# Expert stage: where GpSimd's queue issues the gathers of the experts' rows

## The chip, the cores and the metric

The kernel runs on one core of a Trainium2 chip. Times are device microseconds (us) of that core: the median of 3 runs, 1241.98 us before the change (1241.65 to 1244.17). The profile is of one further execution, taken by the hardware profiler.

The engines are named as in the profile: PE is TensorE, DVE is VectorE, ACT is ScalarE, POOL is GpSimd, SP is SyncE.

## The reference

128 images are cut into 143 patches of 16x16x3 and projected to 128 numbers each; a class row in front and 32 text rows behind make 176 rows an image, 22528 rows in all. Then an attention layer, and then the layer that this case is about. Cut to what matters:

```python
x_flat = x.reshape(N, Dd)                       # 22528 rows of 128, layer-normed
probs = jax.nn.softmax(x_flat @ Wr, axis=0)     # per expert over all rows
vals, idx = jax.lax.top_k(probs.T, C)           # 8 experts, 1024 rows each
selected = x_flat[idx]
h = jax.nn.gelu(jnp.einsum('ecd,edf->ecf', selected, W1) + b1[:, None, :], approximate=False)
out_e = jnp.einsum('ecf,efd->ecd', h, W2) + b2[:, None, :]      # F = 512
weighted = vals[..., None] * out_e
output = jnp.zeros_like(x_flat).at[idx.reshape(-1)].add(weighted.reshape(-1, Dd))
```

A row may be chosen by several experts, and then their results add up. The output is the sum of this and of the rows that went in.

## The kernel before, in words

Each engine has a program of its own, written out by hand, and they meet in semaphores. There is no scheduler: what stands first in an engine's program is issued first.

The kernel has three stages. The image loop (64 pairs of images) writes the rows before the expert layer to `out` and their normed form to a scratch tensor in HBM, `xm_dram`. Then the eight thresholds of the top-k are searched, and for each expert the numbers of its 1024 rows are found (`row`, by `lookup` on TensorE and `find_rows` on VectorE; experts 0 to 3 ahead of the expert stage, 4 to 7 within it). Then comes the expert stage. For expert e:

- GpSimd's queue issues `gather(e)` (L1334): 8 indirect DMAs of 128 rows of 512 bytes each (64 KB) from `xm_dram` into `g`, a part of the tile `xs` with room for RING = 3 experts. It waits for the row numbers (`b_ro`), and from expert 3 on for TensorE to have turned the expert whose place it takes (`c_t`).
- TensorE turns the rows (`turn_gathered`, L684: 8 transposes by the identity, into banks 0 and 1), after it has waited for the gather (`c_g`). ScalarE copies them to `gT` (L876). TensorE makes the val logits (`val_logits`, L692), ScalarE their exp (L879). VectorE splits rows and weights into two halves of precision (`split_inputs`).
- The expert is worked on in two halves of 512 rows, numbered n = 2e and n = 2e + 1. For each TensorE makes `expert_up(n)` (L353 to L355, 12 matmuls of 512 columns), ScalarE the gelu (L890), TensorE `expert_down(n)` (L717, 16 matmuls of 128 columns in the program, which the trace lists as 32), and VectorE adds the bias and weighs (`weigh(n)`, L1262 and L1267) into `y`, a part of the tile `lg_y` with room for 4 halves.
- GpSimd's queue issues `add_rows(n)` (L1344): 4 indirect DMAs of 128 rows, which add to rows of `out` in HBM. Each half waits for its weighed rows (`c_y`). The first half of an expert also waits until all 8 DMAs of the expert before have landed (`c_sc`), since two experts may add to the same row.

TensorE's order in the expert stage is fixed: `expert_up(n)`; for even n then `turn_gathered(n/2 + 1)`; then `expert_down(n - 1)`; for even n then `val_logits(n/2 + 1)`; for odd n up to 7 a `lookup`. So the rows of the next expert are turned between the up product of an expert's first half and the down product of the half before it.

GpSimd's order in the stage is at the end of its program: the first gathers (I call this the head), and then the loop over experts with gathers and scatters. GpSimd does nothing else in this stage.

Of the kernel before, what the change touches and what calls it, by code (L numbers as in the profile page):

```python
# [28 lines left out]
E = 8  # L29
# [16 lines left out]
RANKED = (0, 1, 3, 4, 5, 6, 7, 2)  # L46
LOOK = 4
RING = 3
TW = HALF + 2


def fusion_program(nc, x, txt, tok_w, tok_b, cls, pos, w_up, b_up, w_e2, b_e2, w_kq, b_kq,
# [17 lines left out]
    with ctx:  # L70
        def sb(name, shape, dt=f32):
            return ctx.enter_context(nc.sbuf_tensor(name, shape, dt))
# [114 lines left out]
        dsel = sb("dsel", [HALF, E, COLS], bf16)  # L187
        table = sb("table", [128, E, BLK, TW], bf16)
        tot = sb("tot", [128, BLK, E])
# [8 lines left out]

        g = xs[:].rearrange("p s k n -> p (s k n)")[:, 0:RING * CH * D].rearrange("p (e c d) -> p e c d", e=RING, c=CH)
        gT = numbers[:, 0:2 * CH * 128].rearrange("p (k c n) -> p k c n", k=2, c=CH)  # L200
# [129 lines left out]
        def wait(eng, s, value):  # L330

            if not isinstance(value, int) or value > 0:
                eng.wait_ge(s, value)

        def steps(eng, step):

            for t in range(-2, 2):
                step(t, t % 2)
            with eng.Fori(2, PAIRS - 5, 2) as i:
                step(i, 0)  # L340
                step(i + 1, 1)
            for t in range(PAIRS - 4, PAIRS + 2):
                step(t, t % 2)

        def there(t):
            return not isinstance(t, int) or 0 <= t < PAIRS
# [10 lines left out]
        def looked_up(e):  # L357
            return B[6:8] if e < LOOK else B[0:2]
# [77 lines left out]
        def _(pe):  # L436
# [215 lines left out]
            def lookup(e):  # L652
# [9 lines left out]
                for c in range(CH):  # L662
                    for b in range(BLK):
                        last = pe.matmul(looked_up(e)[c // 4][:, (c % 4) * 96:(c % 4) * 96 + TW],
                                         begun[:, e % 2, b, c * 128:(c + 1) * 128], table[:, e, b, :],
# [7 lines left out]
            def turn_gathered(e):  # L673

                pe.wait_ge(c_g[e % RING], 16 * CH * (e // RING + 1))
                if e == 0:
# [5 lines left out]
                for q in range(2):  # L682
                    for c in range(4):
                        last = pe.transpose(B[q][:, c * 128:(c + 1) * 128], g[:, e % RING, 4 * q + c, :],  # L684
                                            ident_s[:])
# [599 lines left out]
        @block.gpsimd  # L1285
        def _(pool):
            pool.wait_ge(s_const, 1)

            def split_x(t, par, half):
                pool.wait_ge(s_xh, 2 * t + 1 + half)  # L1290
                part = slice(3 * half, 3 * half + 3)
                pool.tensor_tensor(xs_lo[:, part, :], xs[:, par, part, :], xs_hi[:, part, :].bitcast(f32),  # L1292
                                   ALU.subtract).then_inc(s_xl, 1)

            def split_hid0(t):
                pool.wait_ge(s_rh, 2 * t + 1)
                pool.tensor_tensor(hid_lo[:, 0, :], hid[:, 0, :], hid_hi[:, 0, :].bitcast(f32),
                                   ALU.subtract).then_inc(s_rl[0], 1)

            def rstd(t, n, mv, rs, s_r):  # L1300

                pool.tensor_tensor(rs[:, 0, :], mv[:, :, 1], eps_s[0:rs.shape[0], 0:n], ALU.add).then_inc(s_r[0], 1)  # L1302
                pool.wait_ge(s_r[0], t + 1)
                pool.tensor_tensor(rs[:, 1, :], rs[:, 0, :], half_s[0:rs.shape[0], 0:n], ALU.pow).then_inc(s_r[1], 1)  # L1304

            def step(t, par):
                if there(t + 1):
                    pool.wait_ge(s_mv1, t + 2)
                    wait(pool, s_xn, t + 1)
                    rstd(t + 1, 4, mv1, rs1, s_r1)  # L1310
                if there(t + 3):
                    split_x(t + 3, 1 - par, 0)
                    split_x(t + 3, 1 - par, 1)
                if there(t + 1):
                    split_hid0(t + 1)
                if there(t):
                    pool.wait_ge(s_mv2, t + 1)
                    wait(pool, s_xm, t)
                    rstd(t, 4, mv2, rs2, s_r2)
            split_x(0, 0, 0)  # L1320
            split_x(0, 0, 1)
            steps(pool, step)


            for par in range(2):
                pool.wait_ge(s_xs[par], 16 * (PAIRS // 2))
                pool.wait_ge(s_out[par], 16 * (PAIRS // 2))

            def gather(e):
                pool.wait_ge(b_ro, e + 1)  # L1330
                if e >= RING:
                    pool.wait_ge(c_t, 2 * (e - RING) + 2)
                for c in range(CH):
                    pool.indirect_dma_start(out=g[:, e % RING, c, :], out_offset=None, in_=xm_dram,  # L1334
                                            in_offset=bass.IndirectOffsetOnAxis(ap=row[:, e, c:c + 1], axis=0)
                                            ).then_inc(c_g[e % RING], 16)

            def add_rows(n):
                e, q = n // 2, n % 2
                pool.wait_ge(c_y, n + 1)  # L1340
                if q == 0 and e >= 1:
                    pool.wait_ge(c_sc[(e - 1) % 2], 16 * CH * ((e - 1) // 2 + 1))
                for c in range(4):
                    pool.indirect_dma_start(out=rows_dram, in_=y[:, n % 4, c, :], in_offset=None,  # L1344
                                            out_offset=bass.IndirectOffsetOnAxis(
                                                ap=row[:, e, 4 * q + c:4 * q + c + 1], axis=0),
                                            compute_op=ALU.add).then_inc(c_sc[e % 2], 16)

            for e in range(RING):
                gather(e)  # L1350
            for e in range(E):
                if e + RING < E:
                    gather(e + RING)
                add_rows(2 * e)
                add_rows(2 * e + 1)
            for k in range(2):
                pool.wait_ge(c_sc[k], 16 * CH * (E // 2))

# [61 lines left out]
```

## Time and profile before

| | |
|---|---|
| Median of 3 runs | 1241.98 us (1241.65 to 1244.17) |
| Profiled execution, its span | 1261.1 us (no time around the span is shown for it) |
| PE busy | 1033.6 us, 82% |
| DVE busy | 900.1 us, 71% |
| ACT busy | 650.2 us, 52% |
| POOL busy | 648.5 us, 51% |
| Gathers, L1334 | 64 instructions, 63.8 us busy, mean 996 ns |
| Scatters, L1344 | 64 instructions, 103.5 us busy, mean 1618 ns |
| Expert stage | from 1019.5 us (first gather) to the end |

Busy times are of the engine's instructions. For an indirect DMA on GpSimd the time is that of its issue on the engine, not that of the transfer. An engine's share of the whole span says little about one stage: the slices of the page show POOL at five tenths in the image loop, at zero in the search, and at four to eight tenths in the last eight slices.

### The profile page before, as it was taken

The page shows a single profiled execution, that of the slowest core. Times are in us where ns is not written, and L with a number is a line of the kernel's source. Part 1 is how long each engine was busy: PE and PEld are TensorE (multiplying, and loading weights), DVE is VectorE, ACT ScalarE, POOL GpSimd, SP SyncE. Part 2 cuts the span into 40 slices and gives each one's busy share as a digit, 9 for nine tenths or more (in the row PEclk, how much of TensorE's full clock was granted, in tenths as well). Part 3 has the DMA queues.
Part 4 walks back from the last instruction along what each step waited for, and adds up shares of the span by engine and source line. Part 5 has one row for each costly group of instructions (what it writes and reads, how often), then busy time and mean ns, then how long its engine had stood idle before and what let it go on. Part 6 is the DMA issues. An engine that isn't in the chain of part 4 may idle for free. (4 is left out here: it accounts for less than half of the span.)

```text
span 1261.1 us, 25964 instructions
## 1 busy us (share of the span) xinstructions
PE 1033.6 (82%) x7851; PEld 960.1 (76%) x7851; DVE 900.1 (71%) x2949; ACT 650.2 (52%) x1563; POOL 648.5 (51%) x580
## 2 busy tenths in 40 slices
PE   3999999999999999999999999999733353996760
PEld 2998998998899889889889989988722342886660
DVE  2788888888888888888887888888688861452220
ACT  2666656666666665666666666665434102544320
POOL 3555555555555555555555555554200054588875
PEclk8999999999999999999999999999855555998895
DMA  8132332232233233223223322322200011223333
GB/s 312 53 105 81 93 109 81 89 113 81 82 100 101 81 93 109 81 86 113 83 82 93 107 81 88 112 82 79 57 6 0 0 32 35 26 43 40 38 30 27
DMA packets 76844, 97.86 MB, mean 78 GB/s; under 512 B 7759, under 2 KB 66703, under 8 KB 76559
## 3 DMA queue, kind: packets, MB, share of 16 engines
q1 hardware_dynamic: 65551, 89.11, 22.6%
q0 software_dynamic: 11264, 8.40, 5.0%
q8 instruction: 15, 0.25, 0.1%
q14 instruction: 14, 0.11, 0.0%
HBM read 69.49 MB, written 27.98 MB: 77 GB/s over the span
## 5 line engine op out<-in xcount | busy, mean ns | idle before, releaser
L1292 POOL TENSOR_TENSOR parts<-xs,parts 128x858 fp32r<-128x858 f32 x128 | 259.7, 2030 | 222.6 <-ACT parts L746 222.1
L746 ACT CAST parts<-xs 128x858 fp32r<-128x858 f32 x128 | 116.3, 909 | 119.7 <-DMA xs<-in_x 119.7
L967 DVE TENSOR_SCALAR xn<-shared,mv,rs 88x128 f32<-88x128 f32 x256 | 161.9, 690 | 2.1 <-POOL rs L1304 2.1
L353 PE MATMUL bank<-parts 128*128 128x286 f32 (+1 forms) x448 | 154.9, 346 | 10.4 <-POOL parts L1292 10.4
L1304 POOL TENSOR_TENSOR rs<-rs,half_s 88x4 f32<-88x4 f32 x128 | 138.6, 1083 | 10.0
L354 PE MATMUL bank<-parts 128*128 128x286 f32 (+1 forms) x448 | 141.0, 315 | 0.0
L355 PE MATMUL bank<-parts 128*128 128x286 f32 (+1 forms) x448 | 141.0, 315 | 0.0
L761 ACT ACTIVATE shared<-bank,bup_s 128x352 f32<-128x352 f32 x256 | 134.5, 550 | 6.9 <-PE bank L355 2.9
L554 PE MATMUL bank<-emb,probT 88*88 88x128 f32 x1024 | 128.7, 280 | 4.7
L1334 POOL DMA_INDIRECT xs<-xm_dram,row x64 | 63.8, 996 | 129.4 <-DVE row L1225 110.2
L1344 POOL DMA_INDIRECT out<-lg_y,row x64 | 103.5, 1618 | 47.7 <-DVE lg_y L1267 21.4
L554 PEld LDWEIGHTS bank<-emb,probT 88*88 88x88 f32 x1024 | 114.4, 159 | 15.3 <-DVE emb L935 15.1
L497 PE MATMUL bank<-we_s,shared 128*88 128x128 f32 x1024 | 122.2, 272 | 0.0
L942 DVE TENSOR_REDUCE nmax<-bank 88x2 f32<-88x352 f32 x128 | 66.7, 521 | 74.5 <-PE bank L514 69.6
L497 PEld LDWEIGHTS bank<-we_s,shared 128*88 128x88 f32 x1024 | 117.7, 157 | 0.3
L353 PEld LDWEIGHTS bank<-parts 128*128 128x128 f32 x448 | 87.2, 195 | 27.4 <-issue 23.7
L794 ACT ACTIVATE shared<-bank,nmax 88x176 f32<-88x176 f32 x256 | 99.9, 397 | 11.9 <-DVE nmax L942 11.4
L1302 POOL TENSOR_TENSOR rs<-mv,eps_s 88x4 f32<-88x4 f32 x128 | 25.4, 198 | 145.1 <-DVE mv L959 145.1
L353 PE MATMUL bank<-xnT_hi,wup_lo 128*128 128x352 f32 x256 | 89.4, 349 | 10.0 <-DVE xnT_lo L924 10.0
L514 PE MATMUL bank<-kT,qT 64*88 64x176 f32 x512 | 91.1, 318 | 0.0
L354 PEld LDWEIGHTS bank<-parts 128*128 128x128 f32 x448 | 87.2, 195 | 2.3
L355 PEld LDWEIGHTS bank<-parts 128*128 128x128 f32 x448 | 86.5, 193 | 3.1
(175 smaller groups left out, 2434.4 us busy)
## 6 DMA issues: line engine op xcount, KB each, us to landing
xs<-in_x SPq DMA_DIRECT2D x64, 858.0 KB, 4.5
out<-h SPq DMA_DIRECT2D x64, 176.0 KB
xm_dram<-xm SPq DMA_DIRECT2D x64, 176.0 KB
w_s<-in_w SPq DMA_DIRECT2D x2, 2048.0 KB
shared<-in_txt SPq DMA_DIRECT2D x64, 32.0 KB, 2.3
xs<-xm_dram,row POOLq DMA_INDIRECT x64
out<-lg_y,row POOLq DMA_INDIRECT x64
lg_early<-lg_y SPq DMA_DIRECT2D x1, 616.0 KB
```

The source lines that it names most:

```text
L353: pe.matmul(to, w_lo, x_hi, start=start, stop=False)
L354: pe.matmul(to, w_hi, x_hi, start=False, stop=False)
L355: return pe.matmul(to, w_hi, x_lo, start=False, stop=stop)
L497: last = pe.matmul(B[7][0:HALF, c * D:(c + 1) * D], hid[:, 2 + m, c * HALF:(c + 1) * HALF], we2_s[:, m, :], start=(m == 0), stop=(m == 1))
L554: last = pe.matmul(B[7 - 2 * m][0:HALF, qh * D:(qh + 1) * D], probT[:, m, kh, qh * HALF:(qh + 1) * HALF], emb[:, 2 * m + kh, :], start=(kh ...
L746: act.copy(xs_hi[:, part, :], xs[:, par, part, :]).then_inc(s_xh, 1)
L761: act.activation(hid[:, m, :], UP[m][:, 0:2 * TOK], ACT.Relu, bias=bup_s[:, m:m + 1]).then_inc(s_ra, 1)
L794: last = act.activation(prob[:, k, :], B[4 + m][0:HALF, c * TOK:(c + 1) * TOK], ACT.Exp, bias=nmax[:, k:k + 1], accum_out=rsum[:, k:k + 1])
L967: last = dve.tensor_scalar(outs[:, c, :], rows[:, c, :], mv[:, c, 0:1], rs[:, 1, c:c + 1], ALU.subtract, ALU.mult)
L1292: pool.tensor_tensor(xs_lo[:, part, :], xs[:, par, part, :], xs_hi[:, part, :].bitcast(f32), ALU.subtract).then_inc(s_xl, 1)
L1304: pool.tensor_tensor(rs[:, 1, :], rs[:, 0, :], half_s[0:rs.shape[0], 0:n], ALU.pow).then_inc(s_r[1], 1)
L1344: pool.indirect_dma_start(out=rows_dram, in_=y[:, n % 4, c, :], in_offset=None, out_offset=bass.IndirectOffsetOnAxis(ap=row[:, e, 4 * q + ...
```

## The change

GpSimd's queue gathers two experts ahead in the head instead of three, and in the loop the gather of expert e + 2 is issued after the first half of expert e's scatter. Before, the gather of expert e + 3 was issued ahead of both halves of it; with the one at e = 0, four gathers stood ahead of the first scatter. The last gather thus comes in the loop's round e = 5 instead of e = 4. `g` still has room for three experts, and all waits inside `gather` and `add_rows` are the same.

```diff
+AHEAD = 2
@@
-            for e in range(RING):
+            for e in range(AHEAD):
                 gather(e)
             for e in range(E):
-                if e + RING < E:
-                    gather(e + RING)
-                add_rows(2 * e)
-                add_rows(2 * e + 1)
+                for q in range(2):
+                    add_rows(2 * e + q)
+                    if q == 0 and e + AHEAD < E:
+                        gather(e + AHEAD)
```

GpSimd's queue from the second gather on, before the change. `xs<-xm_dram` is a gather, `out<-lg_y` a scatter; `y_ready` is the semaphore of the weighed rows, `rows_added_0` that of a landed scatter, `gathered_turned` that of turned rows:

```order
L1334 DMA xs<-xm_dram,row 128x128 [waits rows_ready]
L1334 DMA xs<-xm_dram,row 128x128 x7
L1334 DMA xs<-xm_dram,row 128x128 [waits rows_ready]
L1334 DMA xs<-xm_dram,row 128x128 x7
L1334 DMA xs<-xm_dram,row 128x128 [waits gathered_turned,rows_ready]
L1334 DMA xs<-xm_dram,row 128x128 x7
L1344 DMA out<-lg_y,row 22528x128 [waits y_ready]
L1344 DMA out<-lg_y,row 22528x128 x3
L1344 DMA out<-lg_y,row 22528x128 [waits y_ready]
L1344 DMA out<-lg_y,row 22528x128 x3
L1334 DMA xs<-xm_dram,row 128x128 [waits gathered_turned,rows_ready]
L1334 DMA xs<-xm_dram,row 128x128 x7
```

The same place after it (its lines are one further down):

```order
L1335 DMA xs<-xm_dram,row 128x128 [waits rows_ready]
L1335 DMA xs<-xm_dram,row 128x128 x7
L1345 DMA out<-lg_y,row 22528x128 [waits y_ready]
L1345 DMA out<-lg_y,row 22528x128 x3
L1335 DMA xs<-xm_dram,row 128x128 [waits rows_ready]
L1335 DMA xs<-xm_dram,row 128x128 x7
L1345 DMA out<-lg_y,row 22528x128 [waits y_ready]
L1345 DMA out<-lg_y,row 22528x128 x3
L1345 DMA out<-lg_y,row 22528x128 [waits rows_added_0,y_ready]
L1345 DMA out<-lg_y,row 22528x128 x3
L1335 DMA xs<-xm_dram,row 128x128 [waits gathered_turned,rows_ready]
L1335 DMA xs<-xm_dram,row 128x128 x7
```

The gathers of experts 2 and 3 have moved behind the first scatter's first half, and the two halves of each scatter are no longer neighbours; the second half of one scatter and the first half of the next are.

TensorE's program is the same in both. Around expert 2's turning it reads (`gathered_2` is the semaphore of expert 2's gather; bank 7 takes the down product of expert 0's second half):

```order
L353 MATMUL bank5<-parts 128x512 [waits gelu_done]
L354 MATMUL bank5<-parts 128x512
L355 MATMUL bank5<-parts 128x512
L684 MATMUL bank0<-ident_s,xs 128x128 [waits gT_ready,val_exp_done,rows_ready,gathered_2]
L684 MATMUL bank0<-ident_s,xs 128x128 x3
L684 MATMUL bank1<-ident_s,xs 128x128 x4
L717 MATMUL bank7<-w2_s,shared 128x128 [waits rows_ready,gelu_done]
L717 MATMUL bank7<-w2_s,shared 128x128 x15
L692 MATMUL bank0<-wr_s,numbers 128x1 [waits gT_ready]
L692 MATMUL bank0<-wr_s,numbers 128x1 x7
```

Nothing moved here: the turning of expert 2 stands ahead of the down product of expert 0's second half, before and after the change.

## Rows read from the trace of the kernel before

**Rows 1.** The page, busy time, share of the span and instructions, all engines.
```profile
PE 1033.6 (82%) x7851; PEld 960.1 (76%) x7851; DVE 900.1 (71%) x2949; ACT 650.2 (52%) x1563; POOL 648.5 (51%) x580
```
**Rows 2.** The chain of waits from 1080 us on, its shares by line.
```profile
by line: POOL out L1344 54.0%; issue 19.6%; POOL xs L1334 15.8%; DMA out<-lg_y,row 5.8%; DVE lg_y L1267 0.4%; POOLq L1342 0.0%; POOLq L1332 0.0%
```
**Rows 3.** GpSimd's timeline: start us, us, what, [idle before it, what ended that].
```profile
1059.24 0.95 POOL L1334 DMA_INDIRECT xs<-xm_dram,row  x1 [0.30 <-issue]
1080.28 1.62 POOL L1344 DMA_INDIRECT out<-lg_y,row  x1 [20.10 <-DVE lg_y L1267]
...
1085.93 1.55 POOL L1344 DMA_INDIRECT out<-lg_y,row  x1 [0.30 <-issue]
1088.84 1.55 POOL L1344 DMA_INDIRECT out<-lg_y,row  x1 [1.35 <-DVE lg_y L1267]
...
1096.88 1.03 POOL L1334 DMA_INDIRECT xs<-xm_dram,row  x1 [0.30 <-issue]
...
1107.20 1.62 POOL L1344 DMA_INDIRECT out<-lg_y,row  x1 [0.30 <-issue]
...
1114.76 1.55 POOL L1344 DMA_INDIRECT out<-lg_y,row  x1 [0.30 <-issue]
...
1184.81 0.94 POOL L1334 DMA_INDIRECT xs<-xm_dram,row  x1 [0.30 <-issue]
...
1199.81 1.55 POOL L1344 DMA_INDIRECT out<-lg_y,row  x1 [0.30 <-issue]
1204.76 1.55 POOL L1344 DMA_INDIRECT out<-lg_y,row  x1 [3.39 <-DMA out<-lg_y,row]
...
1218.00 1.56 POOL L1344 DMA_INDIRECT out<-lg_y,row  x1 [0.30 <-issue]
1221.93 1.55 POOL L1344 DMA_INDIRECT out<-lg_y,row  x1 [2.37 <-DMA out<-lg_y,row]
...
1239.06 1.55 POOL L1344 DMA_INDIRECT out<-lg_y,row  x1 [2.46 <-DMA out<-lg_y,row]
```
**Rows 4.** ScalarE's timeline in the head of the expert stage.
```profile
1052.15 0.27 ACT L879 ACTIVATE vexp<-bank,ngmax 128x8 f32<-128x8 f32 x1 [18.00 <-remote]
...
1059.15 0.69 ACT L890 ACTIVATE shared<-bank,b_s 128x512 f32<-128x512 f32 x1 [5.43 <-issue]
```
**Rows 5.** TensorE's timeline in the expert stage.
```profile
1067.06 3.57 PE L692 MATMUL bank<-wr_s,numbers 128*128 128x1 f32 x16 [12.55 <-ACT numbers L876]
...
1083.37 3.74 PE L717 MATMUL bank<-w_s,shared 128*128 128x128 f32 x32
1086.94 1.84 PE L692 MATMUL bank<-wr_s,numbers 128*128 128x1 f32 x16
...
1162.55 5.32 PE L717 MATMUL bank<-w_s,shared 128*128 128x128 f32 x32
1167.71 1.84 PE L692 MATMUL bank<-wr_s,numbers 128*128 128x1 f32 x16
...
1172.26 3.73 PE L717 MATMUL bank<-w_s,shared 128*128 128x128 f32 x32
...
1187.37 1.97 PE L684 MATMUL bank<-ident_s,xs 128*128 128x128 f32 x8 [8.62 <-DMA xs<-xm_dram,row]
1189.14 5.67 PE L717 MATMUL bank<-w_s,shared 128*128 128x128 f32 x32
1194.64 1.84 PE L692 MATMUL bank<-wr_s,numbers 128*128 128x1 f32 x16
```
**Rows 6.** TensorE by stretches: stretch, us, busy (instructions), granted clock, DMA share, GB/s.
```profile
1155.80:1160.70 4.90, 0.00 (x0) 0.50 0.21 55
1160.80:1165.80 5.00, 5.00 (x24) 0.50 0.38 32
1166.00:1178.70 12.70, 12.70 (x89) 1.00 0.32 33
1019.47:1080.28 60.81, 29.24 (x165) 0.58 0.13 35
```

## The prediction

> **What bounds the kernel now.** I read the page first, then the share of the chain of waits by line, then the timelines of GpSimd and TensorE in the last fifth of the span. The page tells little by itself: GpSimd is busy 51% of the whole span [rows 1], but this is an average over the image loop, the search and the expert stage. In the chain restricted to the expert stage, scatters hold 54.0% and gathers 15.8%, and most of the rest is "issue" (19.6%), the 0.30 us between two of them [rows 2]. So there GpSimd's queue sets the end. Its timeline says how: the last of the head's 32 gather instructions (four experts) starts at 1059.24 and ends at 1060.19, then the queue is idle for 20.10 us until the first rows are weighed, and from 1080.28 it issues without a pause except at three borders late in the stage, 3.39, 2.37 and 2.46 us, where a scatter waits until the one before has landed [rows 3]. TensorE has waits of its own in this stretch, as 8.62 us before 1187.37 [rows 5], and they cost nothing: it is up to two experts ahead.
>
> I call S0 to S7 the starts of the eight scatters' first halves: 1080.28 for S0, 1221.93 for S6, 1239.06 for S7 [rows 3]. From S0 to S6 are 141.65 us, and from S6 to the end of the span 39.17.
>
> The profiled execution's span is 1261.1, 19.1 above the median of 1241.98. The 20.10 us of idle before S0 have about that size. ScalarE's first exp stands 18.00 us late, behind a release that the trace doesn't name, and the first gelu another 5.43 [rows 4]. Span without that idle time: 1241.0. I take it that in the timed runs S0 comes right behind the fourth gather. The change is worked out from S0 on, so this matters only for the head, below.
>
> **What the change does.** No instruction is added or removed: 64 gathers and 64 scatters remain. Gathers 2 and 3 leave the head, and every gather from the third on stands between the halves of a scatter. Three things follow.
>
> First, a new circle between GpSimd and TensorE. TensorE's order doesn't change. After the first product of expert e+1 it turns the gathered rows of expert e+2 (L684), and only then runs the down product of expert e's second half (L717), whose rows the second half of scatter e waits for. Before, gather e+2 was out long before. Now it stands right behind the first half of scatter e. So for e = 0 to 5 the queue issues half a scatter and a gather, and then must wait until that gather has landed, TensorE has turned it and finished the down product, and VectorE has weighed the rows. All of it is on the path, and each piece has a row. First half, from its first scatter to what follows: 7.56 (1107.20 to 1114.76) [rows 3]. Gather, 8 instructions: 10.32 from 1096.88 to the scatter at 1107.20, less the 0.30 between them, 10.02 [rows 3]. Landing: 1.62. Gather 7's last instruction ends at 1185.75, and TensorE, which has waited for its DMA, turns at 1187.37 [rows 3, 5]. Turning, until the down product starts: 1.77 (1187.37 to 1189.14) [rows 5]. Down product after a wait, from its start to what follows: 5.16 (1162.55) and 5.50 (1189.14), mean 5.33 [rows 5]. Weighing, two operations of VectorE, from the product's end to the scatter: 1.90 (1086.94 to 1088.84, where the scatter waited for nothing else) [rows 3, 5].
>
> Sum from S(e) to the second half: 7.56 + 10.02 + 1.62 + 1.77 + 5.33 + 1.90 = 28.20 us.
>
> The down product took 3.57 where TensorE had been at work (1083.37 to 1086.94), so 1.76 of the 5.33 is clock. TensorE's granted clock was 0.50 (1.2 GHz) while it waited for gather 6, until 1160.8, and in the 5.0 us of work after it, and 1.00 (2.4 GHz) from 1166 on [rows 6]. In the changed kernel TensorE stands still for longer, some 19 us an expert, so I take the slow form all six times. The Trainium skill ("TensorE: Matmul & The Clock Gate", section "HAM oscillation — how this bites in real kernels") says that a tensor engine that waits on a transfer in every tile falls back to the slow clock and pays for the start again in each. By that rule it is six times, and the trace agrees at the wait before 1160.8. Without it the sum would be 6 × 1.76 = 10.6 us lower.
>
> Second, the landing at each border. The gather no longer stands between scatter e and the first half of scatter e+1, which waits until scatter e has landed. From the start of the last scatter of an expert to the first of the next I read 4.95 (1199.81 to 1204.76) and 3.93 (1218.00 to 1221.93), and at the third, whose wait is 2.46 instead of 2.37, 4.02: mean 4.30 [rows 3]; the fourth scatter of a half starts 5.65 after its first (1080.28, 1085.93). So S(e+1) comes 5.65 + 4.30 = 9.95 us after the second half's start. TensorE needs less: from the end of that down product, 4.55 for val logits and up product (1167.71 to 1172.26), 3.57 for the down product and 1.90 for the weighing are 10.02, and 1.90 of it was counted, so 8.12 [rows 5]. The landing covers it, with 1.8 to spare.
>
> Period: 28.20 + 9.95 = 38.15 us. Six are 228.9, where 141.65 stood: **+87.2 us**. From S6 on the queue is the old one (no gathers there in either), 39.17.
>
> The Trainium skill ("DMA: Bandwidth & Descriptors", section "Anatomy of one DMA — SWDGE (gpsimd) path") gives a DMA a fixed 2.0 us plus its bytes by 436 GB/s. An estimate by that page for 64 KB is 2.15 us, against the 1.62 after the last gather's issue in this trace; by it the sum would be 3.2 us higher. The trace's figure is used.
>
> Third, the head. The gathers of the head now end at about 1040, and GpSimd waits for the first weighed rows. In the profiled execution it waited for them anyway. In the timed runs I place them by rows: from expert 1's val logits (1067.06) to S0 are 13.22 us [rows 3, 5]. They need expert 1 turned, and its rows land some 1.62 after the second gather, near 1042; by an estimate from these two and the queue's 10.32 a gather they could start about 1046, after the turning and the copies. So S0 would come near 1059.5, against 1060.5, and at the fast clock some 3 us earlier. I take −1, between 0 and −4. A bound lies below this: if the lateness of exp and gelus is made by gathers 2 and 3 and is in the timed runs too, up to the whole 20.1 is given back.
>
> **Sum.** 1241.98 + 87.2 − 1 = 1328 us. (Against the profiled execution: 1080.28 + 228.9 + 39.17 = 1348.4, for 1261.1.) Bounds of the uncertain terms: landing at a border 3.93 to 4.95, −2 to +4; down product 3.57 to 5.50, −11 to +1; head −20 to 0. Above: a slow clock that lasts through val logits as well adds at most 1.7 an expert, 10, where the spare 1.8 doesn't take it.
>
> **Rivals.** Only the queue counts. If TensorE weren't held by the gather, the queue would be busy throughout: 7.56 + 10.32 + 9.95 = 27.83 an expert, six are 167.0, +25.3: 1267 us. For it: this is how the queue bounds the stage now. Against it: L684 stands ahead of L717 in TensorE's order and waits for the gather's semaphore. 4%.
>
> The clock stays low. If TensorE, standing still half the time, never gets the fast clock back: down product 7.1 (twice 3.57), half way 29.97; then val logits and up product 9.1 (twice 4.55) and down 7.1, 16.2, more than the landing's 9.95. Period 46.2, six 277.0, +135.4: 1376 us. For it: in the head, where it works in bursts, the mean clock from 1019 to 1080 is 0.58 [rows 6]. Against it: after the wait for gather 6 the rows have 1.00 from 1166 to 1178.7 [rows 6], and a burst here is as long as that one. 7%.
>
> The head pays for it: faster. Gathers 2 and 3 are 20.5 us of the queue, and ScalarE's late exp and gelus lie beside them [rows 3, 4]. If they cause the 20.10 us and the timed runs have them too, the stage starts that much earlier: 1241.98 − 20.1 = 1222, provided that the circle costs nothing. It decides only where a period grows by less than 3.3 us (20.1 / 6) over the 23.6 that it has now; the pieces above make it 14.5 more. 2%. In part (with the circle) it gives 1309.
>
> The forecast: 87%.
>
> **The numbers.** Faster than before by over 0.2% (which is about what a measurement here can tell): 0.02; within: 0.01; slower: 0.97. Range: 1309 where the head gives back all, 1317 with a fast down product, 1343 with late landings and slow val logits. I give 1307 to 1350; 1267 and 1376 lie outside with 11 in 100, and the edges of the forecast's own spread with some more.
>
> **What would show it.** On GpSimd: between a gather and the second half of a scatter a wait of about 10 us (28.20 − 7.56 − 10.32), six times, released by VectorE's weighing; waits of 2.4 to 3.4 us at seven borders instead of three; S0 to S6 near 229. On TensorE: six waits of some 19 us ahead of L684 (L685 there), released by the gather's DMA, and a granted clock of 0.5 in them. In the chain, L717 and the gathers' landing come in six times. It would be wrong with no wait inside a scatter (then the order doesn't bind), a clock at 0.5 through whole bursts (1376), or a head that starts 20 us earlier.

## The result: 6.2% slower, and the profile after

The changed kernel takes 1319.51 us (median of 4 runs, 1315.61 to 1319.97), the kernel before 1241.82 (4 runs, 1239.53 to 1244.17). The ratio is 1.0623, 95% interval 1.0594 to 1.0652: +77.7 us, where 86 were forecast. The profiled execution is the fastest of the four, with 1315.61 us and a span of 1313.8; the other three are 1319.3 to 1320.0.

GpSimd's timeline (start us, us, what, [idle before it, what ended that]): the first gather and S0, the start of the first scatter; then one period, from the first half of scatter 1 to that of scatter 2; and the last two borders, as I call the places between two experts' scatters:

```profile
1014.74 1.30 POOL L1335 DMA_INDIRECT xs<-xm_dram,row  x1 [110.22 <-DVE row L1226]
...
1049.23 1.62 POOL L1345 DMA_INDIRECT out<-lg_y,row  x1 [13.89 <-DVE lg_y L1268]
...
1087.33 1.55 POOL L1345 DMA_INDIRECT out<-lg_y,row  x1 [2.43 <-DMA out<-lg_y,row]
...
1094.76 1.02 POOL L1335 DMA_INDIRECT xs<-xm_dram,row  x1 [0.30 <-issue]
...
1103.61 0.94 POOL L1335 DMA_INDIRECT xs<-xm_dram,row  x1 [0.30 <-issue]
1114.92 2.15 POOL L1345 DMA_INDIRECT out<-lg_y,row  x1 [10.37 <-DVE lg_y L1268]
...
1125.17 1.76 POOL L1345 DMA_INDIRECT out<-lg_y,row  x1 [2.50 <-DMA out<-lg_y,row]
...
1275.59 1.55 POOL L1345 DMA_INDIRECT out<-lg_y,row  x1 [2.38 <-DMA out<-lg_y,row]
...
1292.85 1.55 POOL L1345 DMA_INDIRECT out<-lg_y,row  x1 [2.51 <-DMA out<-lg_y,row]
```

Before, half a scatter, half a scatter and a gather stood without a gap [rows 3]. Now there is a hole of 10.37 us between a gather and the second half, ended by VectorE's weighed rows, and one of 2.5 us at the border, ended by a landing. The chain of waits of the same period shows what fills the hole (start us, us, what):

```profile
1103.61 2.45 DMA xs<-xm_dram,row
1106.06 0.04 issue
1106.10 1.97 PE bank L685 x8
1108.07 5.13 PE bank L718 x32
1113.20 0.02 issue
1113.22 0.70 DVE lg_y L1263
1113.92 0.02 issue
1113.95 0.70 DVE lg_y L1268
1114.65 0.27 issue
1114.92 2.15 POOL out L1345
```

This is the circle, link by link: the gather's landing, the turning (L685), the down product (L718), VectorE's two operations, the scatter. TensorE's timeline has the same three steps by their starts:

```profile
1106.10 1.97 PE L685 MATMUL bank<-ident_s,xs 128*128 128x128 f32 x8 [19.13 <-DMA xs<-xm_dram,row]
1107.86 5.32 PE L718 MATMUL bank<-w_s,shared 128*128 128x128 f32 x32
1113.02 1.84 PE L693 MATMUL bank<-wr_s,numbers 128*128 128x1 f32 x16
```

In the chain from 1049.23 us on, TensorE and the gather's DMA have shares that they didn't have [rows 2]:

```profile
by line: POOL out L1345 34.4%; POOL xs L1335 15.2%; issue 14.8%; PE bank L718 11.3%; DMA out<-lg_y,row 8.6%; DMA xs<-xm_dram,row 5.6%; PE bank L685 4.5%; DVE lg_y L1268 1.6%; DVE lg_y L1263 1.6%; POOLq L1343 0.0%; POOLq L1333 0.0%
```

The waits from 1040 us on (who waited for whom: us in total, times, longest us):

```profile
PE bank L685 <- DMA xs<-xm_dram,row: 114.7, 6, 20.0
POOL out L1345 <- DVE lg_y L1268: 75.2, 7, 13.9
...
POOL out L1345 <- DMA out<-lg_y,row: 17.2, 7, 2.5
```

Six waits of TensorE for a gather, together 114.7 us; seven of GpSimd for weighed rows (one in the head, 13.9, and six in the scatters, 61.3 together); seven landings instead of three.

### The profile page after: what moved, and what is told of

Same layout as the page of the kernel before. It is cut to its first block and busy times, and to the rows that moved or that the text cites. A ratio compares the mean times of both kernels' runs of the same rounds, so it can differ in the third digit from the quotient of the medians.

```text
span 1313.8 us, 25964 instructions
## 1 busy us (share of the span) xinstructions
PE 1033.1 (79%) x7851; PEld 961.5 (73%) x7851; DVE 895.9 (68%) x2949; ACT 650.9 (50%) x1563; POOL 646.6 (49%) x580
## 5 line engine op out<-in xcount | busy, mean ns | idle before, releaser
L354 PE MATMUL bank<-parts 128*128 128x286 f32 (+1 forms) x448 | 153.7, 343 | 10.5 <-POOL parts L1293 10.5
L968 DVE TENSOR_SCALAR xn<-shared,mv,rs 88x128 f32<-88x128 f32 x256 | 158.6, 677 | 1.5 <-POOL rs L1305 1.5
L1263 DVE TENSOR_TENSOR lg_y<-bank,b_s 128x512 f32<-128x512 f32 x16 | 11.1, 692 | 195.4 <-PE bank L718 195.4
L685 PE MATMUL bank<-ident_s,xs 128*128 128x128 f32 x64 | 14.8, 407 | 118.2 <-DMA xs<-xm_dram,row 114.7
L354 PEld LDWEIGHTS bank<-parts 128*128 128x128 f32 x448 | 86.2, 192 | 27.7 <-issue 24.1
L685 PEld LDWEIGHTS bank<-ident_s,xs 128*128 128x128 f32 x64 | 11.9, 213 | 121.0 <-DMA xs<-xm_dram,row 117.2
```

The costliest lines, as they stand in the source:

```text
L354: pe.matmul(to, w_lo, x_hi, start=start, stop=False)
L968: last = dve.tensor_scalar(outs[:, c, :], rows[:, c, :], mv[:, c, 0:1], rs[:, 1, c:c + 1], ALU.subtract, ALU.mult)
```

## The experiments

Each kernel is told by its edit against the kernel before (e2) or the changed one. A ratio is against runs of the kernel before that were timed together with the kernel in question; these were 1244.5 to 1246.7 us in the median, some 3 to 5 us above the 1241.8 of the result. S0 to S7 are, as in the prediction, the starts of the scatters' first halves.

### The kernel before, a second time

Is the idle time of 20.10 us in the trace of before [rows 3] in every run?

> The kernel before, unchanged, profiled once more. Question: is the idle time of 20.10 us between the head's gathers and the first scatter in every execution? Theory (head of the changed kernel starts earlier because four gathers, not the first weighed rows, hold the first scatter): the span is near 1240 us, the first scatter comes 41.0 us after the first gather (four times 10.25) with no idle time above 0.5 us before it, and ScalarE's first exp isn't late. Then the changed kernel's head, 34.5 us from first gather to first scatter, is 6.5 us shorter, where I forecast 1. Rival (the idle time is there in every run, and gathers 2 and 3 make it): span near 1261, first scatter 60.8 us after the first gather; then the changed kernel's head would be 26 us shorter, and the measured loss of 77.7 would need another 19 us of cost that its trace doesn't show.

1242.79 us, span 1240.9. GpSimd's timeline: the first gather, the stretch around the first scatter, and its three waits after it:

```profile
1020.71 1.29 POOL L1334 DMA_INDIRECT xs<-xm_dram,row  x1 [110.28 <-DVE row L1225]
...
1061.38 0.94 POOL L1334 DMA_INDIRECT xs<-xm_dram,row  x1 [0.30 <-issue]
1062.62 1.62 POOL L1344 DMA_INDIRECT out<-lg_y,row  x1 [0.30 <-issue]
...
1184.82 1.55 POOL L1344 DMA_INDIRECT out<-lg_y,row  x1 [2.56 <-DMA out<-lg_y,row]
...
1201.79 1.55 POOL L1344 DMA_INDIRECT out<-lg_y,row  x1 [2.41 <-DMA out<-lg_y,row]
...
1218.83 1.55 POOL L1344 DMA_INDIRECT out<-lg_y,row  x1 [2.38 <-DMA out<-lg_y,row]
```

The idle time isn't there: the scatter follows the gathers at once, and from the first gather (1020.71) to the end nothing stands idle in the queue but three landings. The first trace was of an execution with a late ScalarE in the head [rows 4]. Why it was late there isn't known; it was seen in one of two profiled executions of this kernel, and in none of the others. One of the eight runs of the kernel before beside the next experiments took 1256.32 us, the others 1241.6 to 1248.4; whether that one had such a stop isn't shown.

This trace is the better base. Against it the changed kernel's profiled execution is, from the first gather on:

| | before, second trace | changed | difference |
|---|---|---|---|
| first gather to S0 | 1020.71 to 1062.62: 41.91 | 1014.74 to 1049.23: 34.49 | −7.4 |
| S0 to S6 | to 1201.79: 139.17 | to 1275.59: 226.36 | +87.2 |
| S6 to the end | 39.1 | 38.2 | −0.9 |
| together | 220.2 | 299.1 | +78.9 |

### Three ahead, between the halves

```diff
             for e in range(E):
-                if e + RING < E:
-                    gather(e + RING)
                 add_rows(2 * e)
+                if e + RING < E:
+                    gather(e + RING)
                 add_rows(2 * e + 1)
```

> Three experts' gathers in the head as in the kernel before, but each later one (e + 3) between the halves of scatter e, as in the changed kernel. This is the changed place without the circle: TensorE's rows are gathered a whole expert earlier than it needs them. Theory (the loss is the circle: gather, landing, turning, down product and weighing in a row): no wait between a gather and a second half; a wait for the landing, 2.4 to 2.5 us, at all seven borders instead of three; from first gather to first scatter 34.5 us. First scatter to that of expert 6: 5 x 27.8 + 17.2 = 156.3 (141.7 before), so about 1242 + 14.7 - 6.5 = 1250 us. Rival (it is the place between the halves as such that costs, by the landing of scatters and gathers beside each other): near the changed kernel, 1320.

1257.34 us, ratio 1.0084 (1.0061 to 1.0107). From S0 (1063.47) to S6 (1220.69) are 157.2 us, 156.3 were expected. No second half waits; all seven borders do, for the landing or for weighed rows that come at about the same time:

```profile
1091.89 1.97 POOL L1344 DMA_INDIRECT out<-lg_y,row  x1 [2.42 <-DMA out<-lg_y,row]
...
1119.61 1.79 POOL L1344 DMA_INDIRECT out<-lg_y,row  x1 [2.51 <-DMA out<-lg_y,row]
```

So the place between the halves costs its border and no more: the five periods with a gather are 27.5 to 28.4 us, mean 27.9, where the four of the second trace of before are 25.6 to 26.5, mean 26.1. That is 1.8 us an expert. S0 to S6 is longer by 18.0 us than before (139.2), because a fifth gather, some 10 us, has moved into it from the head, which itself is only 3.6 shorter: S0 waits 7.33 there for its weighed rows. The other part of the changed kernel's loss needs the gather to be only two experts ahead. The head was 38.3 us, where 34.5 were expected; this, and the 1245.7 us of the kernel before beside it where the forecast started from 1242, is why the time is 1257.3 and not the expected 1250.

### Two ahead, in front

The changed kernel with the gather moved ahead of both halves.

```diff
             for e in range(E):
+                if e + AHEAD < E:
+                    gather(e + AHEAD)
                 for q in range(2):
                     add_rows(2 * e + q)
-                    if q == 0 and e + AHEAD < E:
-                        gather(e + AHEAD)
```

> Two experts ahead as in the changed kernel, but gather e + 2 stands ahead of both halves of scatter e, where the kernel before has its gathers. The circle is there, with the first half of the scatter beside it instead of in it. Theory: from a gather's start the second half can come after 10.02 + 1.62 + 1.77 + 5.0 + 1.9 = 20.3 us, the queue itself needs 17.9, so a wait of about 2.4 us between the halves and none at the borders that have a gather; period 27.8. First scatter to that of expert 6 about 26.6 + 4 x 27.8 + 20.3 = 158, head 34.5: about 1242 + 16.5 - 6.5 = 1252 us. Rival (what costs is that gathers are only two ahead, wherever they stand): 1320 as the changed kernel. Rival 2 (the queue alone counts): 26.6 + 4 x 25.5 + 19.9, no waits between the halves: 1243.

1256.72 us, ratio 1.0077 (1.0051 to 1.0103). S0 (1061.74) to S6 (1218.35) 156.6 us, 158 expected; the head 38.6, 34.5 expected, so that the 1252 us of the forecast were missed by nearly 5. The second halves wait for weighed rows, by the little that the circle is longer than the half scatter beside it:

```profile
1098.42 2.09 POOL L1345 DMA_INDIRECT out<-lg_y,row  x1 [2.51 <-DVE lg_y L1268]
...
1126.11 1.55 POOL L1345 DMA_INDIRECT out<-lg_y,row  x1 [2.12 <-DVE lg_y L1268]
```

"Two ahead" by itself costs no more than "between the halves" by itself, ten to twelve us each. Together they cost 77.7, because in the changed kernel nothing stands beside the circle: the first half is over before the gather, and the second half is what the circle ends in.

### Turned later

The changed kernel, GpSimd's queue untouched. TensorE turns the next expert's rows one half later, behind the down product; ScalarE's copies and VectorE's splits move with it.

```diff
-                ahead = n // 2 + 1 if n % 2 == 0 and n // 2 + 1 < E else None
+                ahead = n // 2 + 1 if n % 2 == 1 and n // 2 + 1 < E else None
                 expert_up(n)
-                if ahead is not None:
-                    turn_gathered(ahead)
                 if n >= 1:
                     expert_down(n - 1)
+                if ahead is not None:
+                    turn_gathered(ahead)
...
-                if n % 2 == 0 and n // 2 + 1 < E:
+                if n % 2 == 1 and n // 2 + 1 < E:
                     keep_gT(n // 2 + 1)
...
-                if n % 2 == 0 and n // 2 + 1 < E:
+                if n % 2 == 1 and n // 2 + 1 < E:
                     split_inputs(n // 2 + 1)
```

> The changed kernel, GpSimd's queue untouched, but the circle cut on the other side: TensorE turns the next expert's rows one half later, after the down product of that half, and ScalarE's copies and VectorE's splits move with it. No down product then stands behind a gather that stands behind its own expert's first half. Theory: the waits of 10 us between the halves go, the borders keep 2.4 to 2.5 us, period 27.8 instead of 37.7: from first scatter to expert 6's 167 (226.4 in the changed kernel): about 1242 + 25.3 - 6.5 = 1261 us, or some us less, since the first product's rows come without the second expert's turning ahead of them. Rival (the tensor engine's stop and start and its clock are the cost, not the order): the waits stay and the time stays above 1300.

1262.74 us, ratio 1.0139 (1.0121 to 1.0158). With the changed kernel's queue, nearly four fifths of the loss are gone. S0 (1049.46) to S6 (1218.15) is 168.7 us, where 167 were expected. The waits of 10 us are away, the borders' are left:

```profile
1106.14 1.55 POOL L1345 DMA_INDIRECT out<-lg_y,row  x1 [2.44 <-DMA out<-lg_y,row]
...
1134.18 1.55 POOL L1345 DMA_INDIRECT out<-lg_y,row  x1 [2.44 <-DMA out<-lg_y,row]
```

TensorE still waits six times for a gather there (34.0 us in all, 7.2 at most), and it costs nothing, since no second half of a scatter waits for what follows. Its order, not its idle time, was the cost. What is left, +1.4% or 17 us, is the rival "only the queue counts" of the prediction, whose queue is never held by TensorE. By the traces it is 29.5 us more from S0 to S6 (168.7 against 139.2; the rival has 25.3, against the longer 141.65), less 10.4 in the head (first gather to S0 31.5 instead of 41.9), less 1.0 behind S6.

### TensorE kept busy

Two kernels are to take the slow clock out of the circle: matmuls whose results nobody reads fill TensorE's wait for the gather, 72 in the first, 81 in the second. The wait itself comes behind them. (Lines are six further down than in the changed kernel.)

```diff
-                pe.wait_ge(c_g[e % RING], 16 * CH * (e // RING + 1))
+                if e < 2:
+                    pe.wait_ge(c_g[e % RING], 16 * CH * (e // RING + 1))
...
+                if e >= 2:
+                    for _ in range(72):
+                        pe.matmul(B[0][:, :], w1_hi[:, (e - 1) % 2, 0:128], gT_hi[:, (e - 1) % 2, 0:4, :],
+                                  start=True, stop=True)
+                    pe.wait_ge(c_g[e % RING], 16 * CH * (e // RING + 1))
```

> The changed kernel with 72 matmuls of 128 x 512 ahead of each turning from expert 2 on, in the time in which TensorE waits for the gather (they write bank 0 again, which the turning then overwrites; nothing is computed by them). About 16.4 us of work in a wait of 19 to 20. This takes the slow clock out of the circle and leaves all else. Theory (the circle counts, and 1.4 us of the down product and 0.9 of the turning in it are clock): down product 3.6 instead of 5.0 to 5.5, turning 0.9 instead of 1.77, period 35.4 instead of 37.7, six of them 14 us: 1305. Rival (the clock doesn't matter, since the landing or the queue ends last): 1319 as the changed kernel. If most of the loss were the clock, it would come near 1242.

1322.64 us, ratio 1.0600 (1.0565 to 1.0635); of the 14 us expected some 3 came, no more than the noise. The trace has both cases in one execution, the fast clock kept and lost. TensorE's timeline of the second circle and of the third:

```profile
1117.58 1.09 PE L691 MATMUL bank<-ident_s,xs 128*128 128x128 f32 x8 [2.52 <-DMA xs<-xm_dram,row]
1118.51 3.74 PE L724 MATMUL bank<-w_s,shared 128*128 128x128 f32 x32
...
1153.25 1.94 PE L691 MATMUL bank<-ident_s,xs 128*128 128x128 f32 x8 [2.40 <-DMA xs<-xm_dram,row]
1154.98 4.58 PE L724 MATMUL bank<-w_s,shared 128*128 128x128 f32 x32
```

and the granted clock of the stretches behind these two gaps (stretch, us, busy, clock, DMA share, GB/s):

```profile
1117.60:1126.00 8.40, 8.40 (x66) 1.00 0.01 2
...
1153.30:1159.00 5.70, 5.70 (x37) 0.70 0.00 0
```

The first two periods are 35.7 and 35.8 us (1062.81, 1098.50, 1134.29), near the 35.4 expected. In the other four, with gaps of 2.40, 2.14, 3.71 and 3.70 us, the fast clock was lost in the turning or in the down product behind it, and they are 37.0 to 37.2. With S0 to S6 at 220.0, 6 to 7 us were gained there, and a late S0 (38.5 us after the first gather) took 3 to 4 of them back. So the next kernel closed the gap, and the changed kernel was timed beside it.

> As e5, with 81 matmuls instead of 72, 18.5 us of work in a wait of 19 to 20. In e5 the first two circles ran at the fast clock (periods 35.7), the last four lost it in gaps of 2.1 to 3.7 us that were left, and took 37.0 to 37.3. Theory: with gaps under 2 us all six down products take 3.6, period 35.7, first scatter to that of expert 6's 214 instead of 226 to 227: 12 to 13 us less than the changed kernel of the same call, ratio to the kernel before near 1.052. Rival (what held the last four circles wasn't the clock): periods of 37 again.

> The changed kernel, timed on the same chip as e9, to compare the two: 1.062 of the kernel before, periods 37.8, and a first scatter between 34 and 39 us after the first gather.

1316.11 us, ratio 1.0570 (1.0541 to 1.0599; near 1.052 was expected), against 1324.70, ratio 1.0653 (1.0623 to 1.0682), for the changed kernel. S0 (1062.38) to S6 (1278.15) 215.8 us, where 214 were expected, against 227.1 (1056.10 to 1283.21). TensorE's first circle and its third:

```profile
1064.53 18.66 PE L686 MATMUL bank<-parts 128*128 128x512 f32 x81 [0.41 <-DVE row L1232]
1083.04 1.03 PE L691 MATMUL bank<-ident_s,xs 128*128 128x128 f32 x8
...
1154.59 1.09 PE L691 MATMUL bank<-ident_s,xs 128*128 128x128 f32 x8
1155.52 3.74 PE L724 MATMUL bank<-w_s,shared 128*128 128x128 f32 x32
```

All six down products take 3.74, the turnings 1.03 to 1.10. Five periods are 35.4 to 35.7 us. The first is 37.95, and not by the clock: the 81 matmuls lasted longer than the wait for the gather, so that the turning began 3.3 us after the last gather instruction's end instead of 1.5 to 1.7, and the border behind took 3.18 instead of 2.5. So 11.3 us is what six periods gained, and the clock's price is nearer 14: turning and down product, by their starts, are 1.76 and 5.07 in the mean of the changed kernel's six circles timed here, and 0.92 and 3.57 with the matmuls. Of the 11.3, 2.1 went back in the head (S0 37.1 us after the first gather, 35.0 in the other), which leaves 9.2, and 8.6 were timed. The slow clock is between a tenth and a sixth of the loss of 80 us here and not its cause: the order is.

### The head, again

The changed kernel unedited, for the time from the first gather to S0.

> The changed kernel once more, for its head. In its first profiled execution the first scatter came 34.5 us after the first gather, in e3, whose head starts with the same two gathers but has a third behind them, 38.6. Theory (it is TensorE's clock: in the first it had the fast clock some 6 us earlier, by chance of when the clock rises): between 34 and 39, differing from execution to execution with the granted clock in the head; sum of six periods 226 to 227. Rival (a third gather in the head delays the first weighed rows): 34.5 again, within half a us.

1327.32 us (one run). 35.0 us (1025.15 to 1060.16). S0 to S6 is 227.2. This agrees with the theory and, at half a us from 34.5, with the rival too, so this run alone decides nothing. The head over the traces in which S0 waits for weighed rows, without the first trace of before and without the kernel with the later turning (31.5): 34.5, 35.0 and 35.0 in the changed kernel, 38.5 and 37.1 in the two with matmuls added behind it (whose head is the same until the turning of expert 2), 38.3 and 38.6 with three gathers. With two gathers there are short and long ones, so a long head doesn't need a third gather; whether a third one makes it likelier, two traces can't tell. In the three short ones the up product of expert 0's second half ran at the fast clock (0.23 us from matmul to matmul), in the three of over 38 us at the slow one (0.43), in that of 37.1 it changed on the way. For its 12 matmuls this is 2.4 us, and more in what stands around it. That it is chance alone when the clock rises there isn't shown.

### Two without a loss

GpSimd's queue of the kernel before, with the later turning:

> GpSimd's queue as before the change, with TensorE's later turning of e4 alone. Theory: the queue is the bound and TensorE has slack, so its order costs nothing: within 0.2% of the kernel before. Rival (turning later makes the first products of an expert late, by their split inputs): some us slower, with waits of GpSimd for weighed rows.

1244.98 us, ratio 0.9992 (0.9974 to 1.0009): no difference. With the gathers out early, the order of TensorE costs nothing that is clear of the noise.

With it the gathers may come later, and can fill a border. The last kernel has the later turning, and this queue:

```diff
+            parts_of = {0: (), 1: ((4, 0, 6),), 2: ((4, 6, 8), (5, 0, 5)), 3: ((5, 5, 8), (6, 0, 4)),
+                        4: ((6, 4, 8), (7, 0, 2)), 5: ((7, 2, 8),)}
+            gather(3, range(0, 3))
             for e in range(E):
-                if e + RING < E:
-                    gather(e + RING)
+                for x, c0, c1 in parts_of.get(e, ()):
+                    gather(x, range(c0, c1))
                 add_rows(2 * e)
+                if e == 0:
+                    gather(3, range(3, 8))
                 add_rows(2 * e + 1)
```

> An attempt at something faster than both. TensorE turns later as in e4; the head holds three experts' gathers and 3 of the 8 instructions of the fourth, its other 5 stand between the halves of scatter 0, and the gathers of experts 4 to 7 are spread over the borders 1 to 5, so that border 5, at which the kernel before waits 2.56 us for a landing, has gather instructions in the wait. All instructions are there. Theory: the queue is the bound in the kernel before, with nothing idle in it but three landings; one of three is filled: -2.5 us, 0.2% faster. Rival: the queue's first wait for weighed rows comes earlier than the shortened head covers (35 us after the first gather), and eats it: no change.

1242.08 us (12 runs), ratio 0.9967 (0.9949 to 0.9985): 0.3% faster than the kernel before, and the lowest ratio here. (In this kernel `gather` takes a range of its 8 instructions, and its waits stand ahead of the first of them.) The queue has two waits left instead of three, since border 5 has six gather instructions in it (1174.63 to 1182.17) and its scatter starts without a wait:

```profile
1182.48 1.62 POOL L1345 DMA_INDIRECT out<-lg_y,row  x1 [0.31 <-issue]
...
1200.35 1.55 POOL L1345 DMA_INDIRECT out<-lg_y,row  x1 [2.56 <-DMA out<-lg_y,row]
```

From the first gather to the end 217.5 us (1021.37 to 1238.9), against 220.2 in the second trace of before: 2.7, where 2.5 were expected. Against the kernel that differs in the queue alone, the one with the later turning, it is 1.6 (219.1 there), and the intervals of the two ratios overlap: the wait that is gone is shown, what it is worth only roughly.

## Why the prediction was right, and where it was off

1328 us were forecast and 1319.5 measured; the direction, the circle and the range held; the head was mis-sized. By the prediction's own steps:

- **The circle.** From S(e) to the second half 28.20 us were worked out. In the period shown above it is 27.59 (1087.33 to 1114.92): 18.77 to the turning (19.20 forecast: the first half 7.43 instead of 7.56, the gather 9.79 instead of 10.02, the landing 1.55 instead of 1.62), 1.76 to the down product (1.77), 5.16 for it (5.33), 1.90 for the weighing (1.90). Over the six circles the down product is 4.84 to 5.37, mean 5.00, so this term was 0.3 too long in the mean.
- **The border.** 9.95 forecast, 10.25 there (1114.92 to 1125.17). The landing ended it in each of the six, as forecast.
- **The period.** 38.15 forecast, 37.73 measured (226.36 / 6). Its growth came out at 87.2 us in both, because the base that I took, 141.65, was too long by 2.5: in the second trace it is 139.17, without the waits of 1.35 and 3.39 us [rows 3]. Two errors of 2.5 us cancelled: that the growth is right to a tenth is luck.
- **The slow clock.** I took it in all six circles, 1.76 us each in the down product, 10.6 in all, and so it was: the six down products took 8.6 us more than 3.57 each. The turning too was slow, 1.76 instead of 0.92; its price was in the sum of 28.20, but not in the 10.6 said to be clock. The granted clock was 0.50 in the wait for the gather and in the 4.9 us of work behind it, and 1.00 later, as the rows below show. The Trainium skill ("TensorE: Matmul & The Clock Gate", section "HAM oscillation — how this bites in real kernels") says that such a wait in every tile brings the slow clock back each time. The trace agrees, with turnings of 1.76 us in all six circles.

```profile
1091.00:1106.00 15.00, 0.00 (x0) 0.50 0.27 48
1106.10:1111.00 4.90, 4.90 (x23) 0.50 0.00 0
1113.00:1124.00 11.00, 11.00 (x88) 1.00 0.28 25
```

- **The landing of a gather.** In the chain above, a landing counts 2.45 us from the last instruction's start, and TensorE starts 1.55 after its end (1103.61 + 0.94 to 1106.10); the six are 1.54 to 1.60, against the 1.62 of [rows 3, 5]. The Trainium skill's 2.0 us and the bytes by 436 GB/s ("DMA: Bandwidth & Descriptors", section "Anatomy of one DMA — SWDGE (gpsimd) path") made 2.15 by estimate. By the measurement the price behind the issue is the smaller one.
- **The head: the step that was mis-sized.** I took −1 us, between 0 and −4. It is −7.4 between the two traces (41.91 and 34.49), and −6.9 with the other two of the changed kernel. I had put expert 1's val logits 26.5 us after the first gather, and they came at 24.4 (1039.09 and 1014.74); and I had them, the up product and the down product at the slow clock, 13.22 us to the scatter, and they took 10.1, at the fast one. The head before is also 0.9 longer than the 41.0 I took. The fast case of the text, "some 3 us earlier", came, and with it the val logits were earlier still, so that −7.4 lies outside my 0 to −4.
- **The idle time of the profile.** That the timed runs don't have it was argued from 1261.1 − 20.1 = 1241.0 alone. The second trace shows it: 1240.9.
- **The rivals.** "Only the queue counts" was ruled out for this kernel and came true once TensorE's order was changed. "The clock stays low" didn't occur: behind each of the six slow down products the clock was fast again, and the next down product took 3.73 us. "The head pays for it" had its root in the one odd trace.

The sum of what was off, −6.4 for the head and −0.9 for the stretch behind S6, is nearly all of the 8.5 us.

## What to carry to other kernels

An engine that only issues transfers can still be in a circle with an engine that only computes: ask of each transfer what the engine that needs it does next in its own order, and whether that work feeds something that is queued behind the transfer. Here two small edits (nearer gathers, another place), 0.8% each, made 6.2% together, since no work was left to stand beside the circle; a move of one half in TensorE's order took most of it back, with the queue untouched. And one profiled execution may hold an idle time that the timed runs lack: compare its span with their median before building on it.

## What the runs showed of the hardware

- The granted clock after a short gap wasn't decided by the gap's length alone: after 16.6 us of unbroken matmuls each, the burst behind a gap of 2.52 us had 1.00, the one behind 2.40 had 0.70 in the mean, and the one behind 2.14 had 0.72. In the kernel with 81 matmuls, whose gaps were 0 to 1.80 us, all six down products took 3.74 us.
- A border at which only the landing is waited for costs GpSimd 2.4 to 2.7 us of idle time in every kernel here, with two exceptions (3.39 [rows 3] and 3.18). With six or seven gather instructions in it, a border of the last kernel (1242.08 us) had no wait. A gather instruction takes 1.25 us in the queue, so by estimate two would do; this wasn't run.
- The start of the expert stage differs from execution to execution by up to 10.5 us (first gather from 1014.74 to 1025.26 us) with the same program in front. So spans of single executions can't be compared at the level of 1%; the stretch S0 to S6, at 226.4, 227.1 and 227.2 us in three executions of the changed kernel, can.
